# Two heads' contexts in one quadrant of PSUM, in a two-layer decoder's three attentions

### What is the reference?

```python
# self attention, 16 heads of 8 features, no mask
q, k, v = heads(x @ Wq + bq), heads(x @ Wk + bk), heads(x @ Wv + bv)
output = merge(softmax(q @ k.T / sqrt(8)) @ v) @ Wo + bo
# attention over two past states of 256 tokens each
rq = heads(output @ Wrq + brq)
rk, rv = heads(past @ Wrk + brk), heads(past @ Wrv + brv)      # past: (2, 256, 128)
recursive = merge(softmax(rq @ rk.T / sqrt(8)) @ rv).mean(axis=0)   # over the two pasts
gate = sigmoid(concat(output, recursive) @ Wg + bg)
output = output * (1 - gate) + recursive * gate
```

### What does the change do?

Two heads share a quadrant. `V` and `rV` now hold a head's values at columns 16 to 23 of its 32, the ones at 24, and zeros elsewhere. `head_rows` cuts the 32 stationary columns so that a head of even number puts its values on partitions 0 to 8 of the quadrant and one of odd number on 16 to 24. The first head's product starts the sum, the second is added to it. The bank then holds twice the heads in a column: in self and cross 256 columns are used in place of 512, copied in one ACT copy of that width and turned with two transposes; in the past attention one copy, one turn of four transposes, one normalisation (twice as wide) and one POOL add serve 8 heads, at k = 8 and 0 on ACT and at k = 10 and 2 on PE and DVE. The order of heads follows by another `by_row`. POOL clears `V` and `rV` whole, and DVE's first write into `V` waits for that.

```diff
+HO = 16
+    c.V_rows = c.V.rearrange("p i h v -> p i (h v)")
+    c.rV_rows = c.rV.rearrange("p t h v -> p t (h v)")
-    c.o8 = sb("o8", [P, 2, 2, P // 4])
+    c.o8 = sb("o8", [P, 2, 2, P // 2])
+def head_rows(h):
+    first = h * HV + (0 if h % 2 else HO)
+    return slice(first, first + HV)
+def packed(bank):
+    return bank[:, 0:NH * HO].rearrange("p (h v) -> p h v", v=HO)
...
@@ attention_pe, values @@
-        for h in range(8 * half, 8 * half + 8):
-            j, r, q = h // 2, h % 2, h % 4
-            col = (r * 4 + j % 4) * P
-            last = nc.tensor.matmul(c.ctx_bank[HV * q:HV * (q + 1), h // 4 * P:(h // 4 + 1) * P],
-                                    c.V[:, i % 4, h, :], c.probs[:, (2 * i + half) % 4, col:col + P],
-                                    start=True, stop=True)
+        for a in range(2):
+            for q in range(4):
+                col = (q % 2 * 4 + 2 * a + q // 2) * P
+                last = nc.tensor.matmul(c.ctx_bank[HV * q:HV * (q + 1), half * P:(half + 1) * P],
+                                        c.V_rows[:, i % 4, head_rows(8 * half + 2 * q + a)],
+                                        c.probs[:, (2 * i + half) % 4, col:col + P], start=(a == 0), stop=(a == 1))
@@ attention_pe, turn_ctx @@
-        for g in range(4):
+        for g in range(2):
@@ attention_act, copy_ctx @@
-        nc.scalar.copy(c.o_T[:, i % 2, :], c.ctx_bank).then_inc(s[ph + "ctx"], 1)
+        nc.scalar.copy(c.o_T[:, i % 2, 0:PAIR], c.ctx_bank[:, 0:PAIR]).then_inc(s[ph + "ctx"], 1)
@@ attention_dve, add_v_bias @@
+        elif i == 0 and not cross:
+            dve.wait_ge(*s.after("set_memset", 7))
-        nc.vector.tensor_tensor(c.V[:, i % 4, :, 0:HD], ...
+        nc.vector.tensor_tensor(c.V[:, i % 4, :, HO:HO + HD], ...
@@ attention_dve, normalise @@
-        turned = c.misc.rearrange("p (h v) -> p h v", h=NH)
+        turned = packed(c.misc)
@@ PastPE.values @@
-        elif t == 0:
-            pe.wait_ge(*s.after("rec_ctx", 4 * n + g))
+        elif t == 0 and g % 2 == 0:
+            pe.wait_ge(*s.after("rec_ctx", 2 * n + g // 2))
-                                         c.rV[:, t, 4 * g + q, :], c.probs[:, i % 4, col:col + PAIR],
-                                         start=(half == 0), stop=(half == 1))
+                                         c.rV_rows[:, t, head_rows(8 * (g // 2) + 2 * q + g % 2)], c.probs[:, i % 4, col:col + PAIR],
+                                         start=(t == 0 and g % 2 == 0), stop=(t == 3 and g % 2 == 1))
@@ PastPE.run; PastDVE.run (normalise) alike @@
                 if k == 2 and n:
-                    self.turn_ctx(n - 1, 3)
+                    self.turn_ctx(n - 1, 1)
-                if k in (6, 10, 14):
-                    self.turn_ctx(n, k // 4 - 1)
+                if k == 10:
+                    self.turn_ctx(n, 0)
@@ past_attention_act @@
-                    copy_ctx(n - 1, 3)
-                if k in (4, 8, 12):
-                    copy_ctx(n, k // 4 - 1)
+                    copy_ctx(n - 1, 1)
+                if k == 8:
+                    copy_ctx(n, 0)
@@ PastDVE.normalise @@
-        turned = last_bank(c, n, g).rearrange("p (q v) -> p q v", v=HV)
-        nc.vector.reciprocal(c.recip[:, 0, :], turned[:, :, HD]).then_inc(s["rec_recip"], 1)
+        turned = last_bank(c, n, g).rearrange("p (q v) -> p q v", v=HO)
+        recip = c.recip[:, :, :].rearrange("p a b -> p (a b)")
+        nc.vector.reciprocal(recip, turned[:, :, HD]).then_inc(s["rec_recip"], 1)
...
-                                c.recip[:, 0, :].unsqueeze(2).broadcast_to([P, NH, HD]), ALU.mult)\
+                                recip.unsqueeze(2).broadcast_to([P, 2 * NH, HD]), ALU.mult)\
@@ past_attention_pool @@
-        pool.tensor_tensor(c.rctx[:, :, g * P // 4:(g + 1) * P // 4], c.o8[:, :, 0, :], c.o8[:, :, 1, :], ALU.add)\
+        pool.tensor_tensor(c.rctx[:, :, g * P // 2:(g + 1) * P // 2], c.o8[:, :, 0, :], c.o8[:, :, 1, :], ALU.add)\
...
@@ start, gpsimd @@
-            pool.memset(c.V[:, :, :, HD:HV], 0.0).then_inc(s["set_memset"], 1)
             pool.memset(c.QK_words[:, 1, :], 0.0).then_inc(s["set_zero_rest"], 1)
             pool.memset(c.QK_words[:, 3, :], 0.0).then_inc(s["set_zero_rest"], 1)
             pool.memset(c.rKT_words, 0.0).then_inc(s["set_zero_rest"], 1)
-            pool.memset(c.rV[:, :, :, HD:HV], 0.0).then_inc(s["set_memset"], 1)
+            pool.memset(c.V_rows, 0.0).then_inc(s["set_memset"], 1)
+            pool.memset(c.rV_rows, 0.0).then_inc(s["set_memset"], 1)
+            pool.wait_ge(*s.after("set_memset", 2))
+            pool.memset(c.V[:, :, :, HO + HD:HO + HD + 1], 1.0).then_inc(s["set_memset"], 1)
+            pool.memset(c.rV[:, :, :, HO + HD:HO + HD + 1], 1.0).then_inc(s["set_memset"], 1)
...
-    by_row = np.array([(2 * j + r) * HD + d for r in range(2) for d in range(HD) for j in range(NJ)])
+    by_row = np.array([(8 * (j // 4) + 4 * (j % 2) + 2 * r + j // 2 % 2) * HD + d for r in range(2) for d in range(HD) for j in range(NJ)])
```

More of the change, by code:

```diff
@@ L470, in project_v @@
         if cross and i == 2:
-            pe.wait_ge(*s.after("rec_norm", 4 * NPAIR - 1))
+            pe.wait_ge(*s.after("rec_norm", 2 * NPAIR - 1))
             pe.wait_ge(*s.after("cross_neg", 2))
@@ L531, in values @@
             elif cross:
-                pe.wait_ge(*s.after("rec_ctx", 4 * NPAIR))
+                pe.wait_ge(*s.after("rec_ctx", 2 * NPAIR))
             else:
                 pe.wait_ge(*s.after("set_memset", 7))
-        for h in range(8 * half, 8 * half + 8):
-            j, r, q = h // 2, h % 2, h % 4
-            col = (r * 4 + j % 4) * P
-            last = nc.tensor.matmul(c.ctx_bank[HV * q:HV * (q + 1), h // 4 * P:(h // 4 + 1) * P],
-                                    c.V[:, i % 4, h, :], c.probs[:, (2 * i + half) % 4, col:col + P],
-                                    start=True, stop=True)
+        for a in range(2):
[4 more added lines that the diff above has]
+                                        c.probs[:, (2 * i + half) % 4, col:col + P], start=(a == 0), stop=(a == 1))
         last.then_inc(s[ph + "pv"], 1)
@@ L818, in past_v @@
             last = nc.vector.scalar_tensor_tensor(
[L819 removed]
+                c.rV[:, t, :, HO:HO + HD], c.proj_bank[:, t * P:(t + 1) * P].rearrange("p (h d) -> p h d", h=NH), 0.5,
                 c.b_rv_half[:, :].rearrange("p (h d) -> p h d", h=NH), ALU.mult, ALU.add)
@@ L1149, in turn_ctx @@
         c, pe, s = self.c, self.pe, self.s
-        pe.wait_ge(*s.after("rec_ctx", 4 * n + g + 1))
-        self.claim("rec_norm", 4 * n + g + 1)
+        pe.wait_ge(*s.after("rec_ctx", 2 * n + g + 1))
+        self.claim("rec_norm", 2 * n + g + 1)
         for v in range(2):
@@ L1154, in turn_ctx @@
                 last = self.nc.tensor.transpose(self.bank[:, (2 * v + past) * P:(2 * v + past + 1) * P],
-                                                c.o_T[:, g, past * PAIR + v * P:past * PAIR + (v + 1) * P], c.ident_f[:, :])
+                                                c.o_T[:, 2 + g, past * PAIR + v * P:past * PAIR + (v + 1) * P], c.ident_f[:, :])
         last.then_inc(s["rec_o_turned"], 1)
@@ L1159, in turn_sum @@
         c, pe, s = self.c, self.pe, self.s
-        pe.wait_ge(*s.after("rec_ctx_sum", 4 * n + 4))
+        pe.wait_ge(*s.after("rec_ctx_sum", 2 * n + 2))
         self.claim("rec_ctx_t", n + 1)
@@ L1209, in in_cross @@
             self.bank, self.misc_free = self.c.proj_bank, ("rec_exp", ALL_STEPS)
-            self.turn_ctx(n, 3)
+            self.turn_ctx(n, 1)
         if (t, place) == (2, 1):
@@ L1249, in run, with last_bank @@
         self.values(NPAIR - 1, STEPS - 2)
-def last_bank(c, n, g=3):
-    return c.proj_bank if (n, g) == (NPAIR - 1, 3) else c.misc
+def last_bank(c, n, g=1):
+    return c.proj_bank if (n, g) == (NPAIR - 1, 1) else c.misc
 def past_attention_act(c, act):
@@ L1268, in copy_ctx @@
     def copy_ctx(n, g):
-        act.wait_ge(*s.after("rec_pv", STEPS * n + 4 * g + 4))
+        act.wait_ge(*s.after("rec_pv", STEPS * n + 8 * g + 8))
         if n:
-            act.wait_ge(*s.after("rec_o_turned", 4 * n + g - 3))
-        nc.scalar.copy(c.o_T[:, g, :], c.ctx_bank).then_inc(s["rec_ctx"], 1)
+            act.wait_ge(*s.after("rec_o_turned", 2 * n + g - 1))
+        nc.scalar.copy(c.o_T[:, 2 + g, :], c.ctx_bank).then_inc(s["rec_ctx"], 1)
     def copy_neg(n, q):
@@ L1312, in in_cross @@
         if (t, place) == (2, 0):
-            copy_ctx(n, 3)
+            copy_ctx(n, 1)
         if (t, place) == (2, 1):
@@ L1435, in in_cross @@
         if t == 2:
-            self.dve.wait_ge(*self.s.after("rec_norm", 4 * n + 3))
-            self.normalise(n, 3)
+            self.dve.wait_ge(*self.s.after("rec_norm", 2 * n + 1))
+            self.normalise(n, 1)
         if t == 4:
@@ L1461, in run @@
                 if k == 2 and n:
-                    self.normalise(n - 1, 3)
-                if k in (6, 10, 14):
-                    self.normalise(n, k // 4 - 1)
```

(18 more changed lines are left out.)

9 lines of the change are left out of this document (4 added, 5 removed), and 4 rows, old and new, of the table each.

### Where does the old version spend its time?

How to read it: one execution, slowest core, us unless ns; L and a number is a source line. 1 busy time by engine, 2 the same in 40 slices (tenths; PEclk the granted TensorE clock), 3 DMA queues, 4 the chain that set the end, 5 groups by cost and what they waited for, 6 DMA issues and landing times.

```text
span 633.0 us, 14406 instructions
## 1 busy us (share of the span) xinstructions
PE 537.8 (85%) x5354; PEld 296.8 (47%) x5354; DVE 460.0 (73%) x1049; ACT 344.3 (54%) x588; POOL 216.0 (34%) x349
## 2 busy tenths in 40 slices
PE   2587888699999999999998788877999986979784
PEld 0254554223333333333334555654434465879673
DVE  4465666778899998998954577755678645977786
ACT  2165566347787778778766466551100153417761
POOL 6113211701111322340233333252442275676542
PEclk9999999769999999999999799999999998979999
DMA  5448541030001011010101033014556700001001
GB/s 151 112 113 216 150 131 37 3 101 2 2 3 52 4 49 52 3 51 14 41 2 52 19 102 90 17 47 166 182 185 226 268 17 1 2 9 42 2 18 51
DMA packets 44546, 44.08 MB, mean 70 GB/s; under 512 B 6903, under 2 KB 35319, under 8 KB 44343
## 3 DMA queue, kind: packets, MB, share of 16 engines
q1 hardware_dynamic: 42460, 42.01, 22.6%
q10 hardware_dynamic: 2016, 1.15, 0.7%
HBM read 25.18 MB, written 1.18 MB: 42 GB/s over the span
## 4 chain that ended last, share of the span: by engine, by line
PE 56%; DVE 14%; ACT 11%; issue 7%; DMA 6%; POOL 4%; ACTq 1%; SPq 1%; DVEq 0%; POOLq 0%
PE banks L1143 11%; PE banks L1123 7%; ACT probs L685 5%; PE banks L1737 5%; PE banks L1062 4%; PE banks L448 4%; PE banks L538 4%; PE banks L1154 3%; DVE rec_negmax L1372 3%; DMA past_mem<-gates 2%; PE banks L521 2%; DMA shared<-neg_T 1%; DVE negmax L827 1%; DVE left L398 1%; PE banks L496 1%
## 5 line engine op out<-in xcount | busy, mean ns | idle before, releaser
L1372 DVE TENSOR_REDUCE rec_negmax<-banks 128x2 bf16<-128x512 f32 x256 | 168.3, 688 | 26.0 <-PE banks L1062 20.6
L1265 ACT ACTIVATE probs<-banks 128x1024 f32<-128x1024 f32 x128 | 131.0, 1026 | 50.6 <-PE banks L1123 50.0
L827 DVE TENSOR_REDUCE negmax<-banks 128x8 bf16<-128x1024 f32 x64 | 78.2, 1222 | 50.3 <-PE banks L496 50.3
L1062 PE MATMUL banks<-shared 62*128 62x512 bf16 x256 | 98.2, 401 | 3.5 <-DVE rec_negmax L1372 3.5
L1123 PE MATMUL banks<-shared 64*128 64x256 bf16 x512 | 98.2, 280 | 1.6 <-DMA shared<-rec_neg_T 1.6
L1143 PE MATMUL banks<-probs,past_mem 128*32 128x256 f32 x1024 | 83.8, 399 | 2.0 <-ACT o_T L1272 2.0
L685 ACT ACTIVATE probs<-banks 128x1024 f32<-128x1024 f32 x64 | 65.5, 1024 | 29.9 <-PE banks L521 29.7
L1737 PE MATMUL banks<-shared,w_r 128*128 128x512 f32 x128 | 60.2, 605 | 6.4 <-DVE shared L1851 6.4
L1123 PEld LDWEIGHTS banks<-shared 64*128 64x128 bf16 x512 | 30.1, 94 | 74.6 <-issue 68.4
L1851 DVE TENSOR_TENSOR shared<-past_mem,out_T 128x512 f32<-128x512 f32 x64 | 42.7, 693 | 15.6 <-DMA past_mem<-gates 14.6
L1479 POOL TENSOR_TENSOR rctx<-o 128x64 f32<-128x64 f32 x32 | 10.2, 318 | 125.5 <-DVE o L1393 125.4
(11 more groups left out here) (248 smaller groups left out, 1016.7 us busy)
## 6 DMA issues: line engine op xcount, KB each, us to landing
past_mem<-gates SPq DMA_DIRECT2D x64, 256.0 KB, 4.9
shared<-qk_parts SPq DMA_DIRECT2D x90, 128.0 KB, 2.5
shared<-past_mem SPq DMA_DIRECT2D x30, 128.0 KB, 2.5
xk_T<-in_x_T SPq DMA_DIRECT2D x4, 256.0 KB, 3.3
w_r<-in_w_r SPq DMA_DIRECT2D x1, 1024.0 KB, 6.9
shared<-rec_neg_T SPq DMA_DIRECT2D x64, 2.0 KB
xk_T<-in_ctx_T SPq DMA_DIRECT2D x4, 256.0 KB, 3.6
past_mem<-in_ctx_T SPq DMA_DIRECT2D x8, 128.0 KB, 2.2
```

The costliest lines, as they stand in the source:

```text
L827: nc.vector.tensor_reduce(c.negmax[:, i % 2, :].rearrange("p (r j) -> p r j", r=2)[:, :, 4 * half:4 * half + 4], c.max_pair.rearrange("p ( ...
L1062: self.nc.tensor.matmul(c.max_banks[r], c.QT[64 * r:64 * r + 62, g % 2, j, off:off + P], c.rKT[64 * r:64 * r + 62, j, :], start=True, stop ...
L1265: nc.scalar.activation(c.probs[:, i % 4, :], c.score_pairs[i % 2], ACT.Exp, scale=HEAD_SCALE)\
L1372: self.nc.vector.tensor_reduce(out, c.max_banks[r].rearrange("p (a t) -> p a t", a=NP_PAST), AX_X, ALU.max, negate=True).then_inc(s["rec_m ...
```

### How fast was the old version?

| | us |
|---|---|
| median of 3 runs | 634.48 (633.09 to 636.98) |
| the profiled execution | 634.75 |
| its span in the trace | 633.0 |
| self attention | about 30 to 110 |
| past attention, first to last value product | 124.3 to 341.2 |
| cross attention, last copy of contexts | 430.2 |

### What happened to the run time?

Change in run time: -1.3%.

The changed kernel takes 627.31 us (median of 4 runs, 625.51 to 629.46) against 635.32 for the kernel before in the same job (4 runs): ratio 0.987, 95% interval 0.983 to 0.991. The forecast was 625.7. In a second job, with five rounds, the ratio was 0.982 (0.977 to 0.988).

What follows compares the result with a forecast made beforehand. PE was taken to bound the past attention until DVE stands in the way, ACT's copy to delay self and cross attention's exponentials. 634.75 - 6.7 - 2.4 gives 625.7 us, range 620.5 to 631.5.

Steps and rivals of the forecast that it cites:

- The past attention, PE: Past attention, each pair: step k = 6 falls 0.68 us to 1.24, step k = 14 falls 0.39 us.
- The past attention, DVE: Past attention: normalising twice as wide delays the maxima 0.22 us; 0.16 us lost twice a pair, 0.32.
- Pairs 0 and 7: First and last pair of the past attention: two turns of 0.59 less the odd loss, 1.1 us each, 2.2 in all.
- The term was 6.7: Whole past attention: 6.7 us less, 4.5 from six middle pairs and 2.2 from the other two; bounds 3.5 to 10.4.
- Self and cross: Self and cross attention: shorter ACT copy lets the exponential start 0.14 us earlier in 17 of 32 slots, 2.4 us.
- DMA is last: Self and cross attention: in slots outside the 17, DMA, routing or PE ends last, so no gain was counted there.
- the slots give nothing: Rival, self and cross attention: another path is as long as the copy, so 628.1 us; chance 0.10.
- The sum: Whole kernel: -6.7 us from past attention and -2.4 from self and cross attention, -9.1 together, giving 625.7 us.
- clock rival: Rival: half-clock stretch at the past attention's start goes, 617.5 to 622, or another 7 us falls into an attention, 629; chance 0.09.
- DVE didn't take over: Rival, past attention: DVE's maxima set the pace once the turns are gone, so 628.9 us; chance 0.20.
- The quadrants don't stall: Rival, self and cross attention: adding in one quadrant makes value products wait, 10 to 31 us, so 636 to 656; chance 0.06.
- The stretch of 17 us at half clock: Start of past attention: after a thin PE stretch at 115 to 120 us, about 17 us at half clock, costing some 8.

Runs made afterwards that it cites:

- the run without the turns: Kernel before, without turning, normalising and adding of context groups 0 and 2 of each pair, all copies kept: 626.91 us, ratio 0.984.
- an unfilled hand-over: Opposite of the changed kernel plus 8 unused products on PE between self attention and past attention; that filled kernel took 622.06 us, ratio 0.981.
- the past alone: Kernel before with only the past attention edited, self and cross attention left old: 627.86 us against 635.80, ratio 0.987.
- at the sharpest: Changed kernel with the second head of a quadrant directly behind the first in self and cross attention: 626.89 us, ratio 0.984.

### Why was the prediction right, and where it was not?

**The past attention, PE: right by step.** k = 6 to 1.24, k = 14 to 1.42 against the forecast's 1.41, and the run without the turns shows that the turn, with the normalising behind it, is the cause.

**The past attention, DVE: right.** Reciprocal 349 ns (346), multiplication 424 (415), and the loss of 0.12 us twice a pair (0.16 forecast: part of it comes back in the next step, 1.25 to 1.19). The reciprocal is the place where the rule of the Trainium skill ("VectorE: DVE Perf Modes", the TRN2 errata: a fixed part and one cycle an element) was left for the rows; 16 elements more cost 99 ns, 6.2 ns each, so the rows were right.

**Pairs 0 and 7: too small.** Middle pairs gave 4.7 us (4.5 forecast), pairs 0 and 7 gave 3.4 where 2.2 stood. In pair 7 the step of k = 6 went from 1.80 to 0.90, that of k = 14 from 1.80 to 1.25 and that of k = 13 from 2.57 to 2.00. The forecast counted turns alone there (0.59 each). At k = 6 no wait went: the scores on both sides of the turn, 0.39 us each, now run together in 0.40. At k = 13 the wait for the copy of contexts went, which the forecast didn't count. Pair 0 lies partly at half clock and takes 30.7 to 31.7 us in seven traces with the changed past and an unfilled hand-over, 32.2 to 32.8 in four with the old one, so its 1.65 is good to about half a microsecond. The term was 6.7 and is 8.2.

**Self and cross: the step held, and so did the sum of undisturbed slots; the whole time doesn't show it.** "In 17 of the 32 slots 0.14 us are won" is what the trace has, in each. "17 x 0.14 = 2.4 us" is 2.5 to 3.0 slot by slot, since a few of the other slots got shorter too (c14 to c15 from 5.34 to 5.13). In the pair of traces compared cross attention kept 1.50 us and everything up to the past attention 0.40, because slot 10 went from 5.36 to 7.45. The forecast counted slot 10 among those where "DMA is last" and took its length as fixed; it should have asked what a slot that arrives 1.1 us earlier finds in the DMA engines. The rival "the slots give nothing" had a chance of 0.10 and was nearer to the kernel as it stands than the 2.4 us, though not for its reason (a path as long as the copy): in the slots that wait for nothing else they do save.

**The sum.** -9.1 forecast, -8.0 by medians, -6.6 in the profiled pair. The 2.5 us between the first and the last are three differences that partly cancel: the past gave 1.5 more, the slots 0.5 less (1.9 for 2.4), and 3.5 were lost behind c31, in code that the change doesn't touch, for which the sum had no term. That they went to the clock is argued from the lines above; and since the trace before had less time at half clock than any of the 51 later executions of its kernel, they say nothing of the change. Part of the closeness of 625.7 to the median of 627.31 is luck: the term of the past was 1.5 us too small, the past alone gave 8.3 us by its ratio (1.3% of 635.80), and in the first job the slots added nothing to that. What took their gain there, the wait behind Y or the clock, isn't separated. The prediction's clock rival had 3.3 us for one more stretch of 7 us (629 against 625.7), but placed it in an attention.

**The rivals.** DVE didn't take over: it is busy for 24.49 of 27 us, as before (24.43). The quadrants don't stall: 0.67 us for a value group at the sharpest. The stretch of 17 us at half clock stayed with the change (17.1 or 20.5 us in every trace with an unfilled hand-over), and went only when PE was given work.

### What carries over to other kernels?

An engine that is full in a stage gives back what is taken off it there, step by step, down to the next limit, and that can be read off the trace to a tenth of a microsecond. Work saved in a loop that shares its DMA engines with a schedule of loads of its own moves the loop against those loads: look for the large transfer that a small, urgent one can now fall behind, and put it where nothing waits. When one per cent is at stake, account for the time at half clock in the unedited part of both traces before believing the rest. And where single waits scatter by more than the gain, add up the steps that wait for nothing else, in several traces.

### What was not expected of the hardware?

Eight unused products of 128x256 in 7 us of hand-over bought 3 us in the pair that follows. A 4 KB transfer issued 0.63 us behind one of 1 MB made its slot 8.57 us long, and 4.22 to 4.37 without it. The same code took 200 to 206 us in different kernels, in step with the time at half clock. One slot of cross attention took 7.69 us at full clock and 10.30 to 10.48 with 6.8 us of it at half.
